# Adding up the state outputs of a selective scan on GpSimd in SBUF instead of on TensorE in PSUM

## The diff under test

In the later groups the state outputs are added up in SBUF by GpSimd (`add_y`), from a start that ScalarE writes (`start_y`, the skip term); GpSimd also multiplies by the gate, both halves in one instruction. Group 0 keeps the additions on TensorE, in two score banks that are free then. The bank of `MY` is left to the convolution and the feed-forward output. `hc` has two buffers instead of five. The next group's convolution is issued inside group 0's scan, and its further preparation three steps earlier. No empty slots follow the last unit any more: 15 units lie in the expert stage and 15 in steps, as before. Besides, some small gating tiles are put in PSUM, and two small operations of the layer norm take another form.

```diff
-NX, NDA, NH, NHC, NCS = 2, 4, 4, 5, 4
+NX, NDA, NH, NHC, NCS = 2, 4, 4, 2, 4
...
-LAST_SLOT = UNITS + 4
-EARLY = {-1: 45, 0: 46, 1: 47}
+LAST_SLOT = UNITS - 1
+EARLY = {FIRST: {-1: 11, 0: 13, 1: 15}, BODY: {-1: 45, 0: 46, 1: 47}}
...
-CHAIN_SLOTS = dict(zip(range(MOE_END, LAST_SLOT + 1), (0, 1, 2, 3, 4, 5, 6, 7, 8, 9, 10, 11, 12, 13, 14, 15, 15, 16, 16, 16)))
-TAIL = dict(gate=17, out=(18, 18), add=20, stats=20, var=20, seed=21, newton=22, norm=(23, 24), turn=25, copy=26)
+CHAIN_SLOTS = dict(zip(range(MOE_END, LAST_SLOT + 1), range(15)))
+TAIL = dict(gate=15, out=(17, 17), add=18, stats=19, seed=21, newton=22, norm=(23, 24), turn=25, copy=26)
...
-PRE_FIRST = dict(conv=(0, 0, 1, 1, 2, 2, 3, 3), z0=3, silu=4, low=5, bc=6, dt=(7, 8), copy_low=5, copy_bc=6,
+PRE_FIRST = dict(conv=(None,) * 8, z0=0, silu=1, low=2, bc=3, dt=(4, 5), copy_low=2, copy_bc=3,
...
-        yz = sp
+        y_sum, yz = sp, sp
...
+        g_k, g_m1 = (P[:, a:a + SG * EXPERTS].rearrange("p (s e) -> p s e", s=SG) for a in (64, 128))
+        g_f = P[:, 256:256 + SG]
...
# TensorE
-            def add_y(g, i):
-                pe.wait_ge(m_hc, g * UNITS + i + 1)
-                nc.tensor.matmul(MY, ident, hc[i % NHC][:, :], start=False,
-                                 stop=(i % STATE == STATE - 1)).then_inc(m_y, 1)
...
             def slot(g, i, before=None):
                 if i + 1 < UNITS:
                     spread_b(g, i + 1)
-                if i == -1:
-                    if before is not None:
-                        pe.wait_ge(q_added, before + 1)
-                    skip(g, 0)
-                y = i - 3 if i - 3 < STATE else i - 4
-                if 0 <= i - 3 < STATE or STATE <= i - 4 < UNITS:
-                    if y == STATE:
-                        skip(g, 1)
-                    add_y(g, y)
...
+            def first_y(i):
+                j, n = divmod(i, STATE)
+                pe.wait_ge(m_hc, i + 1)
+                nc.tensor.matmul(S[j], ident, hc[i % NHC][:, :], start=(n == 0), stop=(n == STATE - 1)).then_inc(m_y, 1)
...
             for i in range(-1, LAST_SLOT + 1):
                 slot(0, i)
+                if i >= 2:
+                    first_y(i - 2)
+                if 20 <= i < 20 + TAPS:
+                    conv(1, i - 20)
+            first_y(UNITS - 2)
+            first_y(UNITS - 1)
             for p in range(PAIRS):
                 mamba_out(0, p)
+            pe.wait_ge(m_st, 1)
+            for i in range(TAPS, HALVES * TAPS):
+                conv(1, i)
...
# ScalarE
+            def start_y(g):
+                act.wait_ge(m_dt, g * 2 + 2)
+                for j in range(HALVES):
+                    y0 = nc.scalar.activation(y_sum[:, j, :], xconv[:, j, :], ACT.Copy, scale=W("d_skip")[:, j:j + 1])
+                y0.then_inc(m_y0, 1)
...
# VectorE
-            def gated(g, j):
-                dve.wait_ge(m_y, g * UNITS + (j + 1) * STATE)
...
-                nc.vector.tensor_tensor(yz[:, j, :], MY, silu_z[:, j, :], ALU.mult).then_inc(m_yz, 1)
...
-                        step = mark(nc.vector.scalar_tensor_tensor(ny[:, one], y0[:, one], var_eps[:, one], y0[:, one],
-                                                                   op0=ALU.mult, op1=ALU.mult))
+                        step = mark(nc.vector.tensor_scalar(ny[:, one], y0[:, one], var_eps[:, one], y0[:, one],
+                                                            ALU.mult, ALU.mult))
...
-                        link(nc.vector.tensor_tensor(rstd[:, one], ny[:, one], y0[:, one], ALU.mult))
+                        link(nc.vector.tensor_scalar(rstd[:, one], ny[:, one], y0[:, one], None, ALU.mult))
...
+            def first_gated(j):
+                dve.wait_ge(m_y, (j + 1) * STATE)
+                link(nc.vector.scalar_tensor_tensor(yz[:, j, :], xconv[:, j, :], W("d_skip")[:, j:j + 1], S[j],
+                                                    op0=ALU.mult, op1=ALU.add))
+                gy = nc.vector.tensor_tensor(yz[:, j, :], yz[:, j, :], silu_z[:, j, :], ALU.mult)
+                if j == HALVES - 1:
+                    gy.then_inc(m_yz, 1)
...
# GpSimd
+            def add_y(g, i):
+                if i == 0:
+                    pool.wait_ge(m_y0, g)
+                pool.wait_ge(m_hc, g * UNITS + i + 1)
+                if i % STATE:
+                    pool.wait_ge(m_y, g * UNITS + i)
+                y = y_sum[:, i // STATE, :]
+                nc.gpsimd.tensor_tensor(y, y, hc[i % NHC][:, :], ALU.add).then_inc(m_y, 1)
+
+            def product(g, i):
                 pool.wait_ge(m_h, g * UNITS + i + 1)
...
+            def slot(g, i):
+                if i >= 0:
+                    product(g, i)
+                if i >= 1:
+                    add_y(g, i - 1)
+
+            def gated(g):
+                add_y(g, UNITS - 1)
+                pool.wait_ge(m_y, g * UNITS + UNITS)
+                nc.gpsimd.tensor_tensor(yz[:, :, :], y_sum[:, :, :], silu_z[:, :, :], ALU.mult).then_inc(m_yz, 1)
...
+                    if kind in (BODY, NO_PRE) and k == TAIL["gate"]:
+                        gated(g + 1)
```

More of the change, by code:

```diff
@@ L40 @@
     w_bc3=(128, HALVES * PARTS * 2 * STATE), w_dt=(DT_RANK, DI), w_out=(128, HALVES * DM),
-    conv_b=(128, HALVES), b_dt=(128, HALVES), a_log=(128, HALVES * STATE), skip=(128, HALVES * 128))
+    conv_b=(128, HALVES), b_dt=(128, HALVES), a_log=(128, HALVES * STATE), d_skip=(128, HALVES))
 REST_W = dict(
@@ L85 @@
 VALUES, RECIP, TURN_R, SCALE, PROJECT_O, ADD, SEED, NORM, TURN_X = 4, 4, 5, 5, 6, 7, 8, 8, 9
-LAST_SLOT = UNITS + 4
-EARLY = {-1: 45, 0: 46, 1: 47}
-MOE_SLOT = len(EARLY) - 1
+LAST_SLOT = UNITS - 1
+EARLY = {FIRST: {-1: 11, 0: 13, 1: 15}, BODY: {-1: 45, 0: 46, 1: 47}}
+MOE_SLOT = len(EARLY[BODY]) - 1
 MOE_END = MOE_SLOT + 15
-CHAIN_SLOTS = dict(zip(range(MOE_END, LAST_SLOT + 1), (0, 1, 2, 3, 4, 5, 6, 7, 8, 9, 10, 11, 12, 13, 14, 15, 15, 16, 16, 16)))
-TAIL = dict(gate=17, out=(18, 18), add=20, stats=20, var=20, seed=21, newton=22, norm=(23, 24), turn=25, copy=26)
+CHAIN_SLOTS = dict(zip(range(MOE_END, LAST_SLOT + 1), range(15)))
+TAIL = dict(gate=15, out=(17, 17), add=18, stats=19, seed=21, newton=22, norm=(23, 24), turn=25, copy=26)
 PRE_BODY = dict(conv=(18, 19, 20, 21, 22, 23, 24, 25), z0=27, silu=28, low=29, bc=30, dt=(31, 32), copy_low=30, copy_bc=31,
                 split=(32, 33), exp=(34, 35), log=(35, 36), delta=(36, 37), delta_x=(38, 39), part=(32, 33, 34, 35))
-PRE_FIRST = dict(conv=(0, 0, 1, 1, 2, 2, 3, 3), z0=3, silu=4, low=5, bc=6, dt=(7, 8), copy_low=5, copy_bc=6,
-                 split=(7, 8), exp=(9, 9), log=(10, 10), delta=(11, 11), delta_x=(12, 12), part=(8, 9, 10, 11))
+PRE_FIRST = dict(conv=(None,) * 8, z0=0, silu=1, low=2, bc=3, dt=(4, 5), copy_low=2, copy_bc=3,
+                 split=(4, 5), exp=(6, 6), log=(7, 7), delta=(8, 8), delta_x=(9, 9), part=(5, 6, 7, 8))
 FFN = dict(hidden=(38, 39, 40, 41), relu=(39, 40, 41, 42), out=43, add=44, seed=45, norm=47)
 FFN_LAST = dict(hidden=(38, 39, 40, 41), relu=(39, 40, 41, 42), out=43, add=44, seed=45, norm=47)
-LINKS = {FIRST: 24, BODY: 91}
+LINKS = {FIRST: 26, BODY: 91}
 def build(nc, x_tok_d, x_pad_d, ctx_d, mamba_d, conv_d, rest_d, const_d, sel_d, out_d):
@@ L178, in build @@
         o_T = [sb(f"o_T{i}", [128, 128]) for i in range(2)]
-        g_mx = sb("g_mx", [128, SG])
         g_e = sb("g_e", [128, SG, EXPERTS])
-        g_k = sb("g_k", [128, SG, EXPERTS])
-        g_f = sb("g_f", [128, SG])
-        g_m1 = sb("g_m1", [128, SG, EXPERTS])
         g_e2 = sb("g_e2", [128, SG, EXPERTS])
         g_m2 = sb("g_m2", [128, SG, EXPERTS])
+        g_mx, g_first, g_sum = (sb(n, [128, SG]) for n in ("g_mx", "g_first", "g_sum"))
         gate = sb("gate", [128, SG, EXPERTS])
-        g_sum = sb("g_sum", [128, SG])
         act_r = [sb(f"act_r{i}", [128, TOK]) for i in range(NE)]
@@ L208, in build @@
         PT, P, O = (ps[:, i, :] for i in (2, 3, 4))
-        R, MY = [ps[:, i, :] for i in (5, 6)], ps[:, 7, :]
+        R, X = [ps[:, i, :] for i in (5, 6)], ps[:, 7, :]
         P_X, P_Q, P_K, P_V = (P[:, i * 128:(i + 1) * 128] for i in range(4))
@@ L214, in build @@
         MOUT, MTURNED = R[0], R[1]
-        MXC, MZ = [MY, R[0]], [R[1], MY]
+        MXC, MZ = [X, R[0]], [R[1], X]
         MLOW, MBC, MDT = R[0], R[1], R
-        FHID, FOUT = R, MY
+        FHID, FOUT = R, X
+        g_k, g_m1 = (P[:, a:a + SG * EXPERTS].rearrange("p (s e) -> p s e", s=SG) for a in (64, 128))
+        g_f = P[:, 256:256 + SG]
         def tiles(bank):
@@ L240, in build @@
         m_bb, c_out, m_da, m_dbx, m_h = (sem(n) for n in ("m_bb", "c_out", "m_da", "m_dbx", "m_h"))
-        m_hc, m_y, m_yz, m_st = sem("m_hc"), sem("m_y"), sem("m_yz"), sem("m_st")
-        proj = [sem(f"proj{i}") for i in range(6)]
+        m_hc, m_y0, m_y, m_yz, m_st = sem("m_hc"), sem("m_y0"), sem("m_y"), sem("m_yz"), sem("m_st")
+        proj = {l: sem(f"proj{l}") for l in (0, 5)}
```

(52 more changed lines are left out.)

## What the kernel has to compute

```python
x = _layernorm(x + mamba(x))                 # the selective scan, below
x = _layernorm(x + cross_attention(x, ctx))  # x0, 16 heads of 8, 120 keys
x = _layernorm(x + experts(x))               # 2 shared tiles, 8 experts, top 2
x = _layernorm(x + self_attention(x) + x)    # s1, 128 keys
x = _layernorm(x + cross_attention(x, ctx))  # x1, 120 keys
x = _layernorm(x + feed_forward(x))          # quantised

def mamba(x):
    xc, z = split(x @ W_in.T)
    xconv = silu(conv4(xc) + conv_b)
    dt_low, B, C = split(xconv @ W_x.T)
    dt = softplus(dt_low @ W_dt + b_dt)
    A = -exp(A_log)                                    # 256 channels x 16 states
    h[t] = exp(dt[t] * A) * h[t-1] + dt[t] * B[t] * x[t]
    y[t] = sum over the 16 states of h[t] * C[t]
    return ((y + xconv * Dp) * silu(z)) @ W_out.T
```

## Baseline

| what | value |
|---|---|
| median of 3 runs | 1040.61 us |
| profiled execution | 1049.95 us |
| its span | 1048.1 us |
| TensorE matmul busy | 848.9 us (81%) |
| VectorE busy | 745.6 us (71%) |
| ScalarE busy | 520.7 us (50%) |
| GpSimd busy | 377.1 us (36%) |
| mean granted TensorE clock | 0.878 |

### Profiler output for the unedited kernel

One profiled execution on the slowest core, in us unless ns is written; L12 is line 12 of the kernel. 1 busy time (PEld: TensorE's weight loads), 2 busy tenths in 40 slices (PEclk: granted clock), 3 DMA queues, 4 the chain that ended last, 5 costly groups with the idle time before them and its releaser, 6 DMA issues. The chain is left out here.

```text
span 1048.1 us, 15581 instructions
## 1 busy us (share of the span) xinstructions
PE 848.9 (81%) x4480; PEld 472.1 (45%) x4480; DVE 745.6 (71%) x1670; ACT 520.7 (50%) x2170; POOL 377.1 (36%) x270
## 2 busy tenths in 40 slices
PE   6576968786999889587999889687999789778874
PEld 2222434443555445353555445353555455445442
DVE  1997226698987487498896677599797767555663
ACT  3531446233665676132665666332675656226661
POOL 2463410364652121164763121164563221224410
PEclk9789797698999899597999899697899889679996
DMA  5441010121210000222110000122120000000000
GB/s 199 138 136 55 1 52 11 38 81 58 77 31 6 2 21 2 73 77 74 61 52 6 1 22 2 60 69 82 51 61 1 6 1 2 11 0 1 2 1 11
DMA packets 21383, 42.86 MB, mean 41 GB/s; under 512 B 2544, under 2 KB 2928, under 8 KB 21168
## 3 DMA queue, kind: packets, MB, share of 16 engines
q1 hardware_dynamic: 21296, 41.83, 12.4%
HBM read 40.64 MB, written 1.18 MB: 40 GB/s over the span
## 5 line engine op out<-in xcount | busy, mean ns | idle before, releaser
L900 ACT ACTIVATE prob<-ps,n_max 128x120 f32<-128x120 f32 (+1 forms) x768 | 268.3, 366 | 109.7 <-DVE n_max L1194 108.7
L1419 POOL TENSOR_TENSOR k_exp<-k_T,const_w 128x960 f32<-128x960 f32 (+1 forms) x92 | 169.0, 1850 | 314.1 <-ACT k_T L873 233.1
L582 PE MATMUL ps<-k_exp,q_T 128*128 128x480 f32 (+1 forms) x384 | 223.6, 667 | 53.6 <-ACT prob L900 46.1
L1408 POOL TENSOR_TENSOR hc<-h,c_s 128x512 f32<-128x512 f32 x128 | 162.5, 1270 | 218.6 <-DVE h L1129 217.4
L1202 DVE COPY prob_T<-ps 120x512 f32<-120x512 f32 (+1 forms) x192 | 132.2, 688 | 122.9 <-PE ps L593 96.7
L900 ACT ACTIVATION_READ_ACCUMULATOR prob<-ps,n_max 128x1 f32 x768 | 160.7, 209 | 0.0
L1129 DVE TENSOR_TENSOR_SCAN h<-d_a,ps 128x512 f32<-128x512 f32 x128 | 155.5, 1215 | 1.5
L593 PEld LDWEIGHTS ps<-const_w,prob 128*120 128x120 f32 (+1 forms) x768 | 99.9, 147 | 113.5 <-issue 104.2
L1194 DVE TENSOR_REDUCE n_max<-ps 128x4 f32<-128x480 f32 (+1 forms) x192 | 126.2, 657 | 15.7 <-PE ps L582 15.7
L473 PE MATMUL ps<-hc,const_w 128*128 128x512 f32 x256 | 137.0, 624 | 0.3 <-POOL hc L1408 0.3
L593 PE MATMUL ps<-const_w,prob 128*120 128x128 f32 (+1 forms) x768 | 125.0, 289 | 9.0 <-DVE prob_T L1202 5.7
(11 more groups left out here) (149 smaller groups left out, 1044.0 us busy)
## 6 DMA issues: line engine op xcount, KB each, us to landing
c_s<-c_rows SPq DMA_DIRECT2D x128, 256.0 KB, 3.1
rest_w<-rest_w_dram SPq DMA_DIRECT2D x1, 2888.0 KB, 11.8
x_pad<-x_pad_dram SPq DMA_DIRECT2D x4, 262.0 KB, 3.5
x<-x_tok_dram SPq DMA_DIRECT2D x4, 256.0 KB, 3.5
out_dram<-x SPq DMA_DIRECT2D x4, 256.0 KB, 2.1
mamba_w<-mamba_w_dram SPq DMA_DIRECT2D x1, 818.0 KB, 4.6
u<-conv_rep_dram SPq DMA_DIRECT2D x1, 512.0 KB, 5.4
ctx_T<-ctx_T_dram SPq DMA_DIRECT2D x4, 120.0 KB, 2.5
```

The lines of the kernel that those rows point to most:

```text
L582: nc.tensor.matmul(S[k % NS][:, 0:HQ * keys], q_T[:, s * LEN:(s + 1) * LEN], k_exp[s % 2][:, q * HQ:(q + 1) * HQ, 0:keys], start=True, sto ...
L900: ex = nc.scalar.activation(prob[k % NP][:, h_, 0:keys], S[k % NS][:, h_ * keys:(h_ + 1) * keys], ACT.Exp, bias=n_max[k % NP][:, h_:h_ + 1 ...
L1408: nc.gpsimd.tensor_tensor(hc[i % NHC][:, :], h[i % NH][:, :], c_s[i % NCS][:, :], ALU.mult).then_inc(m_hc, 1)
L1419: nc.gpsimd.tensor_tensor(*masked_k(s, half, 2, ATTN[a]["keys"]), ALU.mult).then_inc(at[a, "km"], 1)
```

## On the chip

Change in run time: +0.59%.

| | before | after |
|---|---|---|
| median | 1042.13 us (20 runs, 1037.81 to 1050.16) | 1047.84 us (20 runs, 1042.35 to 1053.94) |
| ratio after to before | | 1.0059, 95% interval 1.0039 to 1.0078 |
| profiled execution | 1049.95 us | 1053.3 us |
| its span | 1048.1 us | 1051.5 us |
| mean granted TensorE clock | 0.878 | 0.853 |

What follows compares the result with a forecast made beforehand. The prediction took TensorE to bound the steps with scan units before the change and GpSimd after, VectorE the expert stage. Gains of 9 + 7 = 16 us from 1040.6 gave 1025 us, range 1002 to 1056.

Steps and rivals of the forecast that it cites:

- TensorE is the limit of the steps with units, and its relief helps: Later groups' attention steps: TensorE is fullest, 61.43 of 65 us, and the change takes about 20 us of it away.
- GpSimd becomes the new limit and 3 us a group are still gained: Same steps: GpSimd then needs 62.4 us and sets the limit, leaving about 3 us gained a group, 9 in all.
- VectorE's old 55.8: Same 65 us window: VectorE's busy time was taken to stay 55.8 us after the change, below GpSimd's 62.4.
- In the expert stage I counted 0: Expert stage: VectorE is the limit, 24.25 of 26 us, so TensorE's relief brings nothing, counted as 0.
- The strongest way to slower: Expert stages, three groups: GpSimd's squares and masks come late, 24 us lost, giving 1058 us; slower overall had chance 0.26.
- Group 0 gives 7 us: First group's first steps: eight convolution taps, 10 us of TensorE, leave them; 7 us counted as gained.

## Looking back

### Why the forecast of a gain was wrong

The main cause of the 0.6% slowdown: the additions that went to GpSimd cost about 36 us, and all the rest of the change gave about 30 back. With each addition cut to 8 columns, which leaves 0.20 of its 1.27 us, the changed kernel took 1011.8 us instead of 1047.8. In the traces of these two kernels 18 us of the cost lie in the expert stages (56.9 us on average from the router's reduction to the first row maximum of the attention, 50.9 with narrow additions), 13 us in the 16 attention steps after them (172.7 us in the three groups together, 159.4 with narrow additions), and 3 us in the stretches from the last step to the router. The two spans differ by 41.5 us, more than the medians; 6 us of that lie in the first group's steps, which vary by as much between kernels that are alike there. Of the 30 us given back, 18 came from parts I had passed over: the kernel before took 1024.4 us with only the small parts of the change, and 16 of the 18 came with three small gating tiles moved to PSUM (ratio 0.9844, 0.9801 to 0.9888). The other 12 came with TensorE's relief.

- **TensorE is the limit of the steps with units, and its relief helps.** This fits the runs: TensorE was busy 52.8 of 55.7 us in 16 such steps of the kernel before, and with narrow additions they took 53.1 us, 4 us less than the 57.1 us of the kernel before with only the small parts of the change. No kernel changed TensorE's load alone there. With the additions at full width nothing of the gain is left in the time: putting an identity matmul that nobody reads back for each unit, 51 us of TensorE time in all, gave a ratio of 1.0067 against 1.0059.
- **GpSimd becomes the new limit and 3 us a group are still gained: the step that failed.** My sum filled a window of 65 us with 62.4 us of GpSimd's work and VectorE's old 55.8, and took the difference of about 3 us as the gain. An addition was sized right at 1.27 us, and GpSimd did become full, but the sum had its waits as free time: 52.2 us of work in the 57.7 us of 16 steps, behind a wait for keys of 4.4 us, 3.9 of it in the steps. Measured, the steps of the three groups went from 55.5, 55.7 and 57.1 us to 59.2, 57.8 and 55.7, that is 4.4 us more in all where 9 less were forecast; the 55.7 is the odd one, as that group took 57.8 to 58.9 us in three other traces with whole additions there. The other thing that failed is VectorE's 55.8: I took its busy time as fixed. In these steps it rose from 48.7 us with narrow additions to 53.3 with full ones, for the same instructions, because a copy of 128 columns took 1.16 us instead of 0.24 and a normalisation 1.19 instead of 0.35. Each lengthened one ends 0.08 to 0.09 us after a GpSimd instruction does: it waited for it. So the second engine that could have set the pace got longer by 4.6 us too, as much as the steps did. The Trainium skill, in "SBUF — State Buffer", section "SBUF: two separate sides", says that VectorE and GpSimd share one pair of SBUF ports as an exclusive lock, which a VectorE operation needs if it runs in a two-port mode, or has two SBUF inputs while GpSimd's instruction reads SBUF. The durations agree: the copy and the normalisation grew, and the reductions from PSUM (0.66 us) and the scans (1.21 us), which have an input in PSUM, did not.
- **In the expert stage I counted 0, since VectorE was the limit: this failed too, and by more.** Two terms were missing, of opposite sign. The additions cost 6.1 us a group: 2.9 up to the last accumulation, because the squares came every 3.45 us where VectorE had needed one every 2.74, and 3.1 after the last accumulation, where VectorE's busy time rose from 14.6 to 17.7 us. The gating tiles in PSUM gave back 4.7. Net, the stage went from 55.7 to 56.9 us.
- **The strongest way to slower.** This rival had the squares late by 0.5 us in each of eight experts and the masks by as much, 8 us a group, all in the expert stage. The distance between squares grew by 0.7 us, but VectorE fell behind in the last three experts only, so that it cost 3 us a group, not 4. The second half was mainly not late masks but VectorE's blocked operations, and the 13 us in the steps were not in it. That its 1058 us is 10 us above the 1047.8 measured is no test of it: it had neither these 13 us nor the 16 that the gating tiles gave.
- **Group 0 gives 7 us.** Not settled. With the old order put back the ratio was 1.0095 (1.0056 to 1.0133) against 1.0059 (1.0039 to 1.0078): a gain of about 4 us, with intervals that overlap.
- **The small parts left out of the sum.** The diff showed them and I gave them no term, though the trace of before had their price: 0.66 us at mean for a multiplication of 32 columns, on the path at the start of an expert stage. The two layer-norm operations in another form gave nothing that can be told (the kernel before took a ratio of 0.9830 with them and the gating tiles, 0.9844 with the tiles alone). The two operations themselves fell from 0.40 to 0.22 and from 0.51 to 0.21 us at mean, and the copy and the normalisation that follow them rose from 0.22 to 0.42 and from 0.35 to 0.61. So the wait for GpSimd moved to the next operation that can be held up.

What stays open is which of the two, GpSimd's own time or the VectorE operations held up by it, sets the pace of the 16 steps: no kernel separated them, both fell together with narrow additions. At the end of the expert stage the case is clearer, as GpSimd still waited 3.0 us for VectorE there, but this split too is read from busy times and not from a kernel of its own. How the 12 us that came with TensorE's relief divide between the relief, the gate taken from VectorE and the first group's new order was not measured either.

### What to carry to other kernels

Before moving work to GpSimd, add up not only its own time, and the waits that it cannot use, but also the VectorE operations beside it that have their inputs in SBUF: here a copy of 0.24 us took 1.16 at mean in the steps, as it lasted until the GpSimd instruction beside it was over, and where VectorE is near the limit that time is lost. The reverse was cheap here: small VectorE tiles made beside a busy GpSimd were better kept in PSUM, which took the kernel before from 1045.6 to 1027.6 us with nothing else changed. When a diff mixes parts, price the smallest ones too, from the rows where a tiny operation takes far longer than its columns need.

### What was not expected of the hardware

- A VectorE multiplication of 128x32 with both inputs in SBUF took 0.66 us at mean beside GpSimd, and up to 1.20 us; with one input and the output in PSUM 0.20 us. Every gating operation that took over 0.3 us ended within 0.05 us after a GpSimd instruction.
- Among `tensor_scalar` operations on tiny SBUF tiles, one of 128x2 took 0.69 us in the changed kernel where it had taken 0.17, and another up to 1.21 us, while all 96 of the same two kinds with 128x1 kept to 0.14 to 0.15 us.
- GpSimd's instructions were not longer for it: products took 1.27 us and squares 1.04 us before and after. In these traces the engine whose instructions grew was VectorE.
- The granted TensorE clock fell to 0.50, its lower level of 1.2 GHz, in the whole stretch after the last accumulation when TensorE was busy 7.7 of 19.7 us. With narrow additions it was 0.50 there too, and that stretch took 16.6 us as in the kernel before at 0.68.
